# Attention heads side by side in the halves of TensorE's array, in plain fp32

## The diff under test

Scores and values are formed in plain fp32 without splitting anything. A block pair u holds the same query columns of both heads of a tile: head 0 multiplies in rows 0 to 63 of the array, head 1 in rows 64 to 127, each into a bank of its own. For the values the heads write to rows 0 to 63 and 64 to 127 of one bank, that is, they use the two column halves of the array, in turns. A transposed block is copied once, that of head 0 by ScalarE, that of head 1 by VectorE. Keys, values and queries are used as they are loaded or computed, so the splits and the doubling DMAs are gone, and the multiplication with the factors moves from GpSimd to VectorE, which reads the bank. The factors' products alternate between the heads too. The order on TensorE becomes: transposes of pair u, scores of pair u+2, values of pair u-1. The preparation of the dense part is placed in the pairs of DENSE_AT. The diff is cut; what is left out removes splits and copies of the same kind, or renames.

```diff
 R_BANKS = (0, 1, 5, 6)
 NORMAL_FIRST = 11
 G4 = 4
+DENSE_AT = {5: (-9,), 6: (-8, -7), 7: (-6, -5), 8: (-4, -3), 9: (-2, -1)}
...
         negm = sb(attention, "negm", [P, RING])
         prob = sb(attention, "prob", [P, RING * S])
-        pT_hi = sb(attention, "pT_hi", [P, 2 * KT * S], F32R)
-        pT_lo = sb(attention, "pT_lo", [P, 2 * KT * S], F32R)
-        k1_hi = sb(attention, "k1_hi", [P, 2 * D], F32R)
-        k1_lo = sb(attention, "k1_lo", [P, 2 * D], F32R)
-        k_hi = sb(attention, "k_hi", [P, 2 * 2 * D], F32R)
-        k_lo = sb(attention, "k_lo", [P, 2 * 2 * D], F32R)
+        pT = sb(attention, "pT", [P, RING * S])
...
 
-            def double_keys(t):
-
-                for part, src in ((k_hi, k1_hi), (k_lo, k1_lo)):
-                    for r in range(2):
-                        for half in range(2):
-                            sp.dma_start(f32(part[half * DH:(half + 1) * DH, (2 * t.b + r) * D:(2 * t.b + r + 1) * D]),
...
-            queries(tile(0, 1))
-
-            def attend(t, more=True):
+            def attend(t):
 
                 n = tile(t.k, t.c + 2)
...
+                    sp.wait_ge(s_score[r], KT * (t.i + 1))
+                keys(n)
+                for r in range(2):
+                    sp.wait_ge(av_ready[r], KT * (t.i + 1))
                 values(n)
-                sp.wait_ge(k_split, t.i + 1)
-                sp.wait_ge(s_score, 2 * KT * t.i + 2 * KT)
-                double_keys(n)
-                queries(n)
-                if more:
-                    keys(tile(t.k, t.c + 4))
-
-            with sp.Fori(0, TT // 2 - 2) as k:
...
             gather(L2, 1, tab2, xn_dram, 1)
-            def split_keys(t):
-                b = t % 2
-                pool.wait_ge(k_raw[b], 16 * (t // 2))
-                if t >= 4:
-                    pool.wait_ge(k_loaded[b], 128 * (t // 2 - 1))
-                hi, lo, raw = (buf(z, b) for z in (k1_hi, k1_lo, kraw))
-                step(pool.tensor_copy(hi, raw))
-                pool.tensor_tensor(lo, raw, f32(hi), ALU.subtract).then_inc(k_split, 1)
...
-                    parts = buf(v2, b, KT * 2 * P).rearrange("p (k n) -> p k n", k=KT)[:, :, r * P:(r + 1) * P]
-                    hi, lo = parts[:, :, r * DH:(r + 1) * DH], parts[:, :, (1 - r) * DH:(2 - r) * DH]
-                    raw = buf(vraw, b, KT * P).rearrange("p (k n) -> p k n", k=KT)[:, :, r * DH:(r + 1) * DH]
-                    step(pool.tensor_copy(hi, raw))
-                    ins = pool.tensor_tensor(lo, raw, f32(hi), ALU.subtract)
...
 
-                pool.wait_ge(inv_done, t + 1)
-                pool.wait_ge(av_done, 2 * t + 2)
-                a = buf(av, t % 2)
-                step(pool.tensor_tensor(a, a, buf(inv_row, t % 2), ALU.mult))
+                pool.wait_ge(av_done, t + 1)
                 x_t = xs[:, t * D:(t + 1) * D]
-                pool.tensor_tensor(x_t, x_t, a, ALU.add).then_inc(x_added, 1)
+                pool.tensor_tensor(x_t, x_t, buf(av, t % 2), ALU.add).then_inc(x_added, 1)
...
-            def probs_hi(k, m):
-                sc.wait_ge(pT_psum, 16 * k + (m + 1))
-                if m % KT == 0 and later(k, m, 2 * KT):
-                    sc.wait_ge(av_ready, 4 * k + (m // KT - 1))
-                sc.activation(pT_block(pT_hi, m), bank[4 + m % 2].rearrange("p (i q) -> p i q", i=KT), copy).then_inc(pT_hi_done, 1)
-
-            def values_lo(t, r):
-
-                half, other = slice(r * DH, (r + 1) * DH), slice((1 - r) * DH, (2 - r) * DH)
-                sc.wait_ge(av_ready, 2 * t.i + (r + 1))
-                if not isinstance(t.i, int) or t.i >= 2:
-                    sc.wait_ge(x_added, t.i - 1)
-                sc.activation(buf(av_lo, t.b)[half], bank[6 + r][other, :], copy).then_inc(av_lo_done, 1)
+            def probs(k, u):
+                sc.wait_ge(pT_psum, 16 * k + (2 * u + 1))
+                if later(k, u, 2):
+                    sc.wait_ge(av_ready[0], 8 * k + (u - 1))
+                sc.activation(pT_of(u, 0), bank[4][:, :], copy).then_inc(pT_ready[0], 1)
 
             def factors(t):
-                sc.wait_ge(inv_psum, t.i + 1)
-                if not isinstance(t.i, int) or t.i >= 2:
-                    sc.wait_ge(x_added, t.i - 1)
-                sc.activation(buf(inv_row, t.b), bank[6][:, :], copy).then_inc(inv_done, 1)
-
-            def step4(k, m):
-                if there(k, m):
-                    probs_hi(k, m)
-                if there(k, m + EXP):
-                    exponent(k, m + EXP)
-                ahead = there(k, m) and there(k, m + 16)
-                if ahead and m % 8 == 6:
-                    query(tile(k, m // 8 + 2))
-                if ahead and m % 8 == 7:
-                    query_hi(tile(k, m // 8 + 2))
-                if m % KT == 0 and there(k, m - 2 * KT):
-                    values_lo(tile(k, m // 8 - 1), m // KT % 2)
-                if m % 8 == 3 and there(k, m - 2 * KT):
-                    factors(tile(k, m // 8 - 1))
+                for r in range(2):
+                    sc.wait_ge(inv_psum[r], t.i + 1)
+                sc.activation(buf(inv_row, t.b), bank[7 - t.b][:, :], copy).then_inc(inv_done, 1)
+
+            def step4(k, u):
+                if there(k, u + 1):
+                    exponent(k, u + 1, 0)
+                if u % KT == 1 and there(k, u - 2):
+                    factors(tile(k, u // KT - 1))
+                if there(k, u):
+                    probs(k, u)
+                if there(k, u + 1):
+                    exponent(k, u + 1, 1)
+                if u % KT == 0 and there(k, u - KT) and there(k, u + KT):
+                    query(tile(k, u // KT + 1))
...
-            def query_lo(t):
-                v.wait_ge(xq_hi_ready, t.i + 1)
-                v.tensor_tensor(buf(xq_lo, t.b), buf(xq, t.b), f32(buf(xq_hi, t.b)), ALU.subtract).then_inc(xq_lo_ready, 1)
-
-            def score_max(k, m):
-                v.wait_ge(s_score, 16 * k + (m + 1))
-                if later(k, m, RING):
-                    v.wait_ge(s_exp, 16 * k + (m - RING + 1))
-                v.tensor_reduce(negm[:, m % RING:m % RING + 1], bank[m % 4][:, :], X, ALU.max, negate=True).then_inc(s_max, 1)
-
-            def probs_lo(k, m):
-                v.wait_ge(pT_hi_done, 16 * k + (m + 1))
-                if m % KT == 0 and later(k, m, 2 * KT):
-                    v.wait_ge(av_ready, 4 * k + (m // KT - 1))
-                v.tensor_tensor(pT_block(pT_lo, m), bank[4 + m % 2].rearrange("p (i q) -> p i q", i=KT),
-                                f32(pT_block(pT_hi, m)), ALU.subtract).then_inc(pT_ready, 1)
-
-            def values_sum(t, r):
-
-                half = slice(r * DH, (r + 1) * DH)
-                v.wait_ge(av_lo_done, 2 * t.i + (r + 1))
-                if not isinstance(t.i, int) or t.i >= 2:
-                    v.wait_ge(x_added, t.i - 1)
-                v.tensor_tensor(buf(av, t.b)[half], bank[6 + r][half, :], buf(av_lo, t.b)[half], ALU.add).then_inc(av_done, 1)
+            def score_max(k, u, r):
+                m = 2 * u + r
+                v.wait_ge(s_score[r], 8 * k + (u + 1))
+                v.tensor_reduce(negm[:, m % RING:m % RING + 1], score_bank(u, r), X, ALU.max, negate=True).then_inc(s_max, 1)
+
...
 
@@ -1329,25 +1215,33 @@
                 v.reciprocal(sums, sums).then_inc(s_sum, 1)
                 v.wait_ge(s_sum, t.i + 1)
                 if not isinstance(t.i, int) or t.i >= 2:
-                    v.wait_ge(inv_psum, t.i - 1)
+                    for r in range(2):
+                        v.wait_ge(inv_psum[r], t.i - 1)
                 v.tensor_scalar(to, sums, tgg[:, 0:1], None, ALU.mult).then_inc(s_inv, 1)
 
-            def step4(k, m):
-                ahead = there(k, m) and there(k, m + 16)
-                if ahead and m % 8 == 3:
-                    query_stats(tile(k, m // 8 + 2))
-                if there(k, m + MAX):
-                    score_max(k, m + MAX)
-                if ahead and m % 8 == 3:
-                    query_mean(tile(k, m // 8 + 2))
-                if there(k, m):
-                    probs_lo(k, m)
-                if ahead and m % 8 == 7:
-                    query_lo(tile(k, m // 8 + 2))
-                if m % KT == 1 and there(k, m - 2 * KT):
-                    values_sum(tile(k, m // 8 - 1), m // KT % 2)
-                if m % 8 == 5 and there(k, m):
-                    inverse_sums(tile(k, m // 8))
+            def attention(t):
+
+                for r in range(2):
+                    v.wait_ge(av_ready[r], KT * t.i + KT)
+                v.wait_ge(inv_done, t.i + 1)
+                if not isinstance(t.i, int) or t.i >= 2:
+                    v.wait_ge(x_added, t.i - 1)
+                v.tensor_tensor(buf(av, t.b), bank[6 + t.b][:, :], buf(inv_row, t.b), ALU.mult).then_inc(av_done, 1)
+
+            def step4(k, u):
+                for r in range(2):
+                    if there(k, u + 1):
+                        score_max(k, u + 1, r)
```

(166 more changed lines are left out.)

102 lines of the change are left out of this document (38 added, 64 removed).

## The program it belongs to

```python
x = x + tanh(g_xattn[0]) * _L0_xattn_ref(_layernorm(x), tok, ctx, ctx, ctx)       # routed
x = x + tanh(g_ffn[0]) * _L0_ffn_ref(_layernorm(x), ...)                           # routed
x = x + tanh(g_xattn[1]) * _L1_xattn_ref(_layernorm(x), ctx, ctx, gamma)           # attention
x = x + tanh(g_ffn[1]) * _L1_ffn_ref(_layernorm(x), ...)                           # dense

def _L1_xattn_ref(q, k, v, gamma):      # q, k, v: [4, 512, 512]; rows are split among the heads
    h = 8                                # 64 rows a head
    qh, kh, vh = (z.reshape(B, h, 64, 512) for z in (q, k, v))
    qk = jnp.einsum('bhdq,bhdl->bhql', qh, kh) / sqrt(64)
    sm = softmax(qk, axis=-1)
    ret = jnp.einsum('bhql,bhdl->bhdq', sm, vh)
    return gamma * ret.reshape(B, 512, 512)
```

## Where the time went without the edit

| | before |
|---|---|
| median time | 797.9 us (797.41 to 801.24) |
| time of the profiled execution's span | 794.9 us |
| TensorE busy (matmul) | 670.3 us (84%) |
| TensorE weight loads | 526.7 us (66%) |
| VectorE busy | 577.8 us (73%) |
| ScalarE busy | 487.7 us (61%) |
| GpSimd busy | 427.6 us (54%) |
| chain that ended last | PE 61%, DVE 11%, issue 9%, ACT 8%, POOL 5%, DMA 5% |
| scores, PE L1650 (two rows of 128) | 62.5 and 51.6 us busy |
| values, PE L1672 (two rows of 128) | 55.6 and 51.7 us busy |
| transposes of blocks, PE L1460 | 79.4 us busy |
| maximum, DVE L1308, x128 | 87.2 us busy, 682 ns each |
| low part of the transposed block, DVE L1314, x128 | 86.5 us busy, 676 ns each |
| exponential, ACT L883, x128 | 88.0 us busy, 688 ns each |
| high part of the transposed block, ACT L890, x128 | 76.6 us busy, 599 ns each |

### Profiler output for the unedited kernel

How to read it: one execution, slowest core, us unless ns; L and a number is a source line. 1 busy time by engine, 2 the same in 40 slices (tenths; PEclk the granted TensorE clock), 3 DMA queues, 4 the chain that set the end, 5 groups by cost and what they waited for, 6 DMA issues and landing times.

```text
span 794.9 us, 14783 instructions
## 1 busy us (share of the span) xinstructions
PE 670.3 (84%) x3591; PEld 526.7 (66%) x3592; DVE 577.8 (73%) x1074; ACT 487.7 (61%) x1002; POOL 427.6 (54%) x504
## 2 busy tenths in 40 slices
PE   2599999858269999999999169989999898868997
PEld 2488888735257777777877047767767676646776
DVE  8545544247948889889888479899898997856653
ACT  4133333324837777777777389898998987744310
POOL 4422222076357777877774366787887864342200
PEclk9999999959559999999999689999999999979999
DMA  5156666276863332232232558778687773000112
GB/s 213 53 182 213 230 209 211 101 114 102 321 209 113 106 106 92 93 106 92 95 104 79 116 121 209 179 178 203 161 198 183 173 197 80 1 1 19 54 61 80
DMA packets 49149, 106.48 MB, mean 134 GB/s; under 512 B 7197, under 2 KB 7197, under 8 KB 48350
## 3 DMA queue, kind: packets, MB, share of 16 engines
q1 hardware_dynamic: 37566, 78.32, 31.6%
q0 software_dynamic: 11552, 27.79, 16.3%
HBM read 59.95 MB, written 23.59 MB: 105 GB/s over the span
## 4 chain that ended last, share of the span: by engine, by line
PE 61%; DVE 11%; issue 9%; ACT 8%; POOL 5%; DMA 5%; DVEq 1%; ACTq 1%; POOLq 0%; SPq 0%
PE bank L1469 36%; PE bank L1460 8%; PE bank L1672 5%; PE bank L1621 4%; PE bank L1650 4%; ACT prob L883 3%; DMA xs<-y_dram,row 3%; POOL xs L572 3%; PE bank L1684 3%; ACT pT_hi L890 2%; DVE pT_lo L1314 1%; POOL id L383 1%; PE bank L1595 1%; DVE hT_lo L1253 1%; DVE from_e L1030 1%
## 5 line engine op out<-in xcount | busy, mean ns | idle before, releaser
L637 POOL TENSOR_TENSOR w_lo<-w,w_hi 128x352 fp32r<-128x352 f32 x117 | 107.2, 945 | 44.8 <-ACT w_hi L809 44.8
L572 POOL DMA_INDIRECT xs<-y_dram,row x48 | 76.9, 1602 | 50.9 <-DMA y_dram<-ysb 35.7
L1308 DVE TENSOR_REDUCE negm<-bank 128x1 f32<-128x512 f32 x128 | 87.2, 682 | 20.4 <-PE bank L1650 18.7
L1460 PE MATMUL bank<-ident,prob 128*128 128x128 f32 x512 | 79.4, 278 | 18.5 <-DVE pT_lo L1314 17.8
L1460 PEld LDWEIGHTS bank<-ident,prob 128*128 128x128 f32 x512 | 61.8, 143 | 45.4 <-issue 28.7
L883 ACT ACTIVATE prob<-bank,negm 128x512 f32<-128x512 f32 x128 | 88.0, 688 | 4.3 <-DVE negm L1308 4.3
L1314 DVE TENSOR_TENSOR pT_lo<-bank,pT_hi 128x512 fp32r<-128x512 f32 x128 | 86.5, 676 | 1.2 <-ACT pT_hi L890 0.5
L890 ACT ACTIVATE pT_hi<-bank 128x512 fp32r<-128x512 f32 x128 | 76.6, 599 | 15.8 <-PE bank L1460 13.7
L809 ACT ACTIVATE w_hi<-w 128x704 fp32r x78 | 61.8, 793 | 34.6 <-PE bank L1469 28.6
L1650 PE MATMUL bank<-k_hi,q 128*128 128x512 f32 x128 | 62.5, 488 | 18.8 <-DVE q L1365 18.8
L556 POOL DMA_INDIRECT xg<-x_in,tab x19 | 21.7, 1142 | 76.0 <-DVE xn L1054 72.5
(11 more groups left out here) (255 smaller groups left out, 1921.0 us busy)
## 6 DMA issues: line engine op xcount, KB each, us to landing
y_dram<-ysb SPq DMA_DIRECT2D x58, 256.0 KB, 2.1
k_hi<-k_hi SPq DMA_DIRECT2D x56, 128.0 KB
k_lo<-k_lo SPq DMA_DIRECT2D x56, 128.0 KB
w<-w1T_in SPq DMA_DIRECT2D x8, 704.0 KB, 4.2
kraw<-ctx_in SPq DMA_DIRECT2D x18, 256.0 KB, 2.8
craw<-ctxT_in SPq DMA_DIRECT2D x4, 1024.0 KB, 8.0
xs<-x_in SPq DMA_DIRECT2D x8, 512.0 KB, 4.8
xn_dram<-xn SPq DMA_DIRECT2D x4, 1024.0 KB, 4.9
```

What stands on the lines that cost most here:

```text
L572: pool.indirect_dma_start(out=xs[:, t * D:(t + 1) * D], out_offset=None, in_=y_dram, in_offset=bass.IndirectOffsetOnAxis(ap=row, axis=0), ...
L637: pool.tensor_tensor(buf(w1_lo, i, H2), first_weights(e, i), f32(buf(w1_hi, i, H2)), ALU.subtract).then_inc(w1_lo_pool, 1)
L1308: v.tensor_reduce(negm[:, m % RING:m % RING + 1], bank[m % 4][:, :], X, ALU.max, negate=True).then_inc(s_max, 1)
L1460: ins = pe.transpose(dst[:, i * P:(i + 1) * P], src[:, i * P:(i + 1) * P], ident[:, :])
```

## A guess before measuring

TensorE was to set attention's pace: a tile of 13.7 us against 14.27 us, 16 times, saves 9 us, plus some 3 us at attention's start; together 12 to 14 us off gives 784 us, range 750 to 832 us.

## Measured

The edit saved 3.5% of the run time.

The changed kernel takes 770.9 us (median of four runs, 770.43 to 771.24) against 798.2 us before in the same series: a ratio of 0.9647, 95% interval 0.9631 to 0.9663, or 27.3 us less. The forecast was 784 us with a range of 750 to 832 us: right in sign, inside the range, and half the measured gain in size.

What follows compares the result with a forecast made beforehand.

Steps and rivals of the forecast that it cites:

- overlap of the halves: Attention on TensorE: passes of different array halves run side by side; without it a tile near 19 us, about 872 us.
- the score pair: Attention scores: only one head's second pass runs beside the other's first; 4 x 3 x 0.42 = 5.0 us a tile.
- Full overlap: Alternative for attention's scores: both heads' passes overlap fully, another 1.7 us off each tile, about 757 us; no chance given.
- the transposes: Attention on TensorE: four transposes of a block take 0.36 us as before the change; 2.9 us a tile.
- the sum: One attention tile on TensorE: transposes, scores, values, factors and handovers, 13.7 us against 14.27 us before, 16 times.
- Values: Attention's value products alternate between heads: 17 half slots of 0.052 us, four times, put at 3.6 us a tile.
- factors: Products spreading the softmax factors in attention, with halves overlapping: 0.9 us a tile.
- each handover between array shapes: Attention on TensorE: switching array shapes estimated at 0.1 us each, 1.3 us a tile.
- the slow tiles at the end: Attention before the change: one row tile measured at 14.27 us, applied to 16 tiles; no slower tiles were named.
- the start of attention: Before attention's first score: the splits and copies ahead of it go, some 3 us more saved.

## Review

### Why the prediction was right in direction and low in size

**Main cause.** The kernel fell from 798.2 to 770.9 us mainly because attention, the stage between about 455 and 690 us, stopped making TensorE wait. Before, TensorE's own steps were 8 x 1.37 + 1.51 = 12.5 us for a row tile of two heads (the transposes, scores and values of eight blocks, and the products that spread the softmax factors). A tile took 14.26 us all the same in the first eleven of the 14 that were timed, and 16.1 us on average in the last three, while VectorE was busy for 13.3 us of a tile and ScalarE for 12.8 us. After, TensorE's own steps are longer, 13.30 us, and each of the 14 tiles takes exactly that. In a steady tile 1.8 us of lost time are gone and 0.8 us of plain fp32 are added, so 1.0 us is gained; with the three slow tiles this makes 19.1 us of the 25.5 us between the two spans.

That the work of both engines on the transposed blocks cost the time is shown in the kernel before: with the copy and the subtraction of the transposed block narrowed to an eighth on both engines, it took 776.0 us against 799.3 us; with VectorE's alone narrowed 801.3 us (against 798.0 us), with ScalarE's alone 795.8 us (against 799.3 us). The change relieves both at once, since it copies each block once and lets the two engines share the copies. Whether it was the sum of their work or the fact that VectorE's pass had to follow ScalarE's on the same block is not shown: narrowing shortens both.

**Right: overlap of the halves.** The prediction took it that TensorE would set the pace and that the heads run beside each other in the row and column halves, and both hold. With both scores in the same row half the changed kernel took 830.0 us (a score step of 1.91 us, not 1.06 us); with the value products ordered head by head instead of alternating, 801.0 us (1.51 us, not 1.03 us). Without the overlap in the row halves the change would have lost, and with the values in the slower order it would have gained nothing. Each of the two is a single run, but 59 and 30 us are far beyond the 0.8 us over which the changed kernel's own times spread. The Trainium skill says this on the page TensorEngine Tiling (Array Packing), section Tiling Modes: different tiles can execute weight loads and matmuls in parallel. The trace agrees, with a score step 1.8 times as fast. Under PSUM Bottleneck the same page advises emptying PSUM with both ScalarE and VectorE; the changed kernel does so (595 ns a copy on ScalarE, 690 ns on VectorE), and no run here leaves it to one engine alone.

**The step that failed: the score pair.** Each plain fp32 product runs as two passes of about 0.42 us (an estimate from the recorded 590 and 279 ns of passes over 512 and 128 columns; with both scores in one half they began 0.44 to 0.51 us apart). The prediction let only the second pass of one head run beside the first of the other, three passes' time a pair, 1.26 us, or 5.0 us a tile before handovers. In the trace both heads' first passes run together and then both second passes, and the whole step with its handover is 1.06 us: 4.2 us a tile where 5.4 us with handovers were expected. Full overlap had been named as the alternative that would give about 757 us.

**A term too small: the transposes.** They were taken over from the kernel before at 0.36 us for four, with a tenth of a microsecond of handover a pair, 3.3 us a tile. Eight now take 1.02 us, 4.1 us a tile. That gave back most of what the scores won, so that the tile came out at 13.3 us against the 13.7 us of the sum. Values (4.1 us with handovers against 4.0) and factors (0.9 us) were right. The 0.1 us for each handover between array shapes came from no row: the whole step of scores took 0.22 us more than two passes' time, that of values 0.15 us more than 17 half slots of 0.052 us.

**A term left out: the slow tiles at the end.** The prediction took 14.27 us from one pair of neighbouring bursts of factors for all 16 tiles. That is right for eleven of the 14 timed ones, but the last three took 14.85, 16.80 and 16.61 us, 5.6 us more than steady ones. TensorE waited longer there (1.90, 1.94 and 1.87 us instead of about 1.0 us), and soon after the last two of these waits its granted clock fell, to 0.62 in one stretch of 4 us and 0.52 in one of 3.5 us, near the lower of its two levels (1.2 GHz); a block then took 2.56 us (682.83 to 685.39) instead of 1.37 us. The mean granted clock of 0.93 over these 48.4 us stands for about 3.4 us (0.07 x 48.4), an estimate. The changed kernel has no idle time before TensorE's work in these tiles, keeps a clock of 1.00 and so escapes both. What made the waits longer there was not tried. So a steady tile won 0.96 us, not 0.57 us, and the slow ones won 5.6 us on top.

**The rest of the kernel.** Expected were 3 us at the start of attention and nothing elsewhere. The first factors came 8.3 us earlier: 2.8 us from the second layer, perhaps since its end no longer shares GpSimd and the DMA queues with splits of values (not tested by a run of its own), 2.0 us to the first score and 3.5 us from there. The first score is earlier in the traces of all the runs: at 459.5 to 461.4 us in the kernels of the old form, at 454.0 to 456.4 us in those of the new. The end of attention with the dense part gave 1.9 us back.

**The sum itself.** The value products come to 17 x 0.052 x 4 = 3.5 us, not 3.6 us, and 9 us in the tiles and 3 us at the start are 12 us; the 784 us take the upper end of "12 to 14 us". Both are small beside the 13 us that were missing.

**What it wasn't.** The copies from SBUF to SBUF had kept the DMAs busy for 0.68 of the time in attention. With as much traffic put back into the changed kernel (0.84 of the time) it took 771.3 us. With both engines narrowed in the kernel before, GpSimd's splits and the copies went on and 23 us came off all the same. Left open is how much the new order of pairs helps by itself: with nearly the old loads put on VectorE and ScalarE (12.6 and 11.7 us a tile) the changed kernel took 779.8 us and a tile 13.86 us.

### What to carry to other kernels

When three engines pass blocks around in order and all are busy nine tenths of the time, taking work from one of them may buy nothing; look for a change that relieves all but the one that shall set the pace, even if it makes that one's own work longer. Two products on different halves of TensorE's array ran side by side best here when they were neighbours in the program, so alternate them. Read a period over many turns of the loop and not from one, and look whether the turns are alike. The engine named as the one waited for need not be the one to relieve: here narrowing VectorE's pass alone gained nothing.

### What the runs showed of the hardware

Plain fp32 products of two heads in different row halves ran with both first passes together and then both second passes: four passes over 512 columns in 1.06 us, against 1.91 us in one half. In the column halves sixteen passes over 128 columns took 1.03 us alternating and 1.51 us head by head; sixteen passes in a row would be 1.66 us at 0.104 us each, an estimate from the recorded 590 and 279 ns of plain passes over 512 and 128 columns, so even the order head by head seems to overlap a little, perhaps where the heads meet. Eight fp32 transposes behind value products in column halves took 1.02 us with their handover, 0.13 us each, while four behind full-width products had taken 0.36 us, 0.09 us each; what makes them slower was not tried. In the timed tiles of the kernel before, the granted clock fell twice, each time soon after TensorE had sat idle for almost 2 us (1.94 us, then 0.62 from 666 to 670 us; 1.87 us, then 0.52 from 682.5 to 686.0 us), while a third such wait (1.90 us, until 649.28 us) was followed by no fall; over the 14 tiles of the changed kernel, which had no such wait, it was 1.00.
